# Sort keys as 16-bit integer rows in the ordering stage of a four-layer graph network

**Profiler page.** The page is one execution under the profiler, slowest core; times in us unless marked ns, Lnnn a source line. Parts: engine busy times, 40 slices in busy tenths (PEclk is TensorE's granted clock), DMA queues, the critical chain, the costliest instruction groups (busy, mean ns, idle before and its releaser), DMA issues. The chain is left out here.

```text
span 11174.6 us, 317325 instructions
## 1 busy us (share of the span) xinstructions
PE 8588.3 (77%) x97527; PEld 6963.3 (62%) x97675; DVE 8220.2 (74%) x17003; ACT 4504.9 (40%) x8976; POOL 1358.2 (12%) x1625
## 2 busy tenths in 40 slices
PE   6144667886888755899994888788899959949996
PEld 5132224664777644899993556433799956648886
DVE  7498777777999866666666666566788877788887
ACT  0021001112666411566663333476677746613333
POOL 0010000110000000566560000000000002200000
PEclk9855555555999855999997999899999979979998
DMA  1100000000444311333333998677455510000000
GB/s 39 13 0 11 4 4 9 11 11 25 160 162 162 123 36 33 116 125 122 123 123 119 306 311 309 226 239 237 133 145 145 145 48 5 5 3 3 3 3 13
DMA packets 617095, 1065.01 MB, mean 95 GB/s; under 512 B 132197, under 2 KB 226381, under 8 KB 617018
## 3 DMA queue, kind: packets, MB, share of 16 engines
q1 hardware_dynamic: 487514, 890.86, 25.3%
q10 hardware_dynamic: 121152, 162.43, 3.9%
q0 software_dynamic: 8352, 10.85, 0.3%
HBM read 869.33 MB, written 194.56 MB: 95 GB/s over the span
## 5 line engine op out<-in xcount | busy, mean ns | idle before, releaser
L2453 POOL TENSOR_TENSOR acc<-acc,m_sum 128x544 f32<-128x544 f32 (+1 forms) x637 | 810.4, 1272 | 1235.3 <-ACT m_sum L2420 1195.0
L2317 DVE TENSOR_TENSOR m_msg<-m_vps,m_msg 128x512 f32<-128x512 f32 (+1 forms) x637 | 427.4, 671 | 414.3 <-PE m_vps L2358 376.5
L2382 PE MATMUL m_sps<-m_msg,m_oh 128*128 128x136 f32 x4900 | 697.3, 286 | 0.0
L2572 DVE BATCH_NORM_STATS2 stats<-t_es 128x512 f32 (+1 forms) x637 | 429.2, 674 | 357.2 <-ACT t_es L2607 351.6
L2780 PE MATMUL u_sps<-u_r,u_oh 128*128 128x128 f32 x4900 | 655.9, 276 | 24.3 <-ACT u_r L2738 24.3
L1429 PE MATMUL sp_out_x<-x,sp_adj_x 128*128 128x128 f32 x4802 | 672.8, 284 | 0.0
L2585 PE MATMUL t_eps<-t_oht,p_parts 128*128 128x512 bf16 x1764 | 486.6, 381 | 237.9 <-DVE t_oht L1495 225.2
L1413 PE MATMUL sp_aps_x<-sp_ohw_x,sp_oh_x 128*128 128x128 bf16 x7350 | 537.4, 221 | 166.1 <-DVE sp_ohw_x L1380 166.0
L2022 PE MATMUL s_qps<-q_parts,s_oht 128*128 128x128 bf16 x7203 | 511.4, 220 | 199.2 <-DVE s_oht L1495 146.8
L2764 PE MATMUL u_zps<-fcs,u_a 128*128 128x128 f32 x4916 | 655.3, 276 | 6.7 <-ACT u_a L2732 6.7
L2663 PE MATMUL g_z<-g_a,fcT 128*128 128x512 f32 (+1 forms) x1274 | 596.7, 600 | 79.9 <-ACT g_a L2651 69.7
(11 more groups left out here) (587 smaller groups left out, 20571.0 us busy)
## 6 DMA issues: line engine op xcount, KB each, us to landing
u_e<-e_tiles SPq DMA_DIRECT2D x591, 256.0 KB, 2.8
e_tiles<-t_es ACTq DMA_DIRECT2D x588, 256.0 KB, 5.4
g_e<-e_tiles SPq DMA_DIRECT2D x588, 256.0 KB, 3.4
s_rows<-bucket_rows SPq DMA_DIRECT2D x148, 768.0 KB, 4.1
m_rows<-bucket_rows SPq DMA_DIRECT2D x148, 768.0 KB, 4.1
t_rows<-bucket_rows SPq DMA_DIRECT2D x148, 768.0 KB, 7.0
s_rows<-bucket_rows SPq DMA_DIRECT2D x49, 896.0 KB, 5.0
m_rows<-bucket_rows SPq DMA_DIRECT2D x49, 896.0 KB, 5.1
```

The lines of the kernel that those rows point to most:

```text
L2382: last = nc.tensor.matmul(sps[x][:, at:at + M], oh[x][:, j * P:(j + 1) * P], msg[x][:, j * M:(j + 1) * M], start=True, stop=True)
L2453: nc.gpsimd.tensor_tensor(at, at, sums[x][:, 0:n * M], ALU.add).then_inc(added, 1)
L2572: nc.vector.bn_stats(stats[:, bass.ds(w * (NQ * 6) + q * 6, 6)], es[x][:, 0:B.held(q) * P]).then_inc(stat[x], 1)
```

**Starting point.**

- time, median of 3 runs: 11173.09 us (11170.17 to 11174.3)
- the profiled execution: its time: 11176.15 us
- its span: 11174.6 us
- mean granted clock of TensorE, share of full speed: 0.838
- TensorE matmul busy: 8588.3 us (77%)
- VectorE busy: 8220.2 us (74%)
- ScalarE busy: 4504.9 us (40%)
- fill stage, first to last matmul into `bf_acc`: 1017.1 to 1771.0 us
- ordering stage, first to last compare: 1790.5 to 2651.8 us

**Task.**

```python
N, E = 6250, 100000
edge_index = jnp.stack([src, dst])          # random nodes, int32
x = _layernorm(x + _L0_gnn_ref(x, edge_index, ...), axis=-1)              # softmax attention over a node's edges
x = _layernorm(x + _L1_gnn_ref(x, src, dst, ...), axis=-1)                # edge network, mean over dst
x = _layernorm(x + _L2_gnn_ref(x, edge_index, edge_weight1, ...), axis=-1)  # normalised graph convolution
x = _layernorm(x + _L3_gnn_ref(x, edge_index, edge_weight, ...), axis=-1)   # weighted sum, then two dense layers
```

**Change tried.** The fill stage now also makes the keys: ScalarE computes 128 times the node's number plus the slot's number, TensorE transposes the result, ScalarE writes it as 16-bit integers, and a DMA stores one row of 50 x 128 keys for each window. The ordering stage loads that row onto all 128 partitions, two windows in buffers. The compare reads this row and the slot's own key, which is now a 16-bit integer written twice side by side. The spread matmuls, the selection matrix and their waits are gone; the ring has three buffers (four where one would be left over), and the one-hot follows the compare by two steps.

```diff
 phase_bucket_fill
@@ tensor, at the end of a window
                     nc.tensor.matmul(acc[:, :], zero_b[:, 0:P], zero_b[:, :], start=False, stop=True).then_inc(win_done, 1)
+                    pe.wait_ge(order_made, w + 1)
+                    pe.wait_ge(keys_out, w + 1)
+                    nc.tensor.matmul(turned_keys[0:NT, :], order[:, :], k["ident"][:, :], start=True, stop=True).then_inc(keys_turned, 1)
@@ scalar
                     act.wait_ge(win_done, w + 1)
+                    act.wait_ge(keys_turned, w + 1)
+                    nc.scalar.activation(order[:, :], acc[:, 0:NT], ACT.Relu, bias=k["iota_p"][:, 0:1], scale=float(P)).then_inc(order_made, 1)
                     act.wait_ge(stored, w * 16 + 16)
                     nc.scalar.copy(lst[:, :], acc[:, :]).then_inc(listed, 1)
+                    act.wait_ge(keys_turned, w + 2)
+                    act.wait_ge(keys_stored, w * 16 + 16)
+                    nc.scalar.copy(keys[:, :], turned_keys[0:NT, :]).then_inc(keys_out, 1)
@@ sync
                     sp.dma_start(B.raw[bass.ds(w * P, P), :], lst[:, :]).then_inc(stored, 16)
+                    sp.wait_ge(keys_out, w + 2)
+                    sp.sem_inc(store_go, 1)
+                    sp.dma_start(B.keys[bass.ds(w, 1), :].rearrange("o (t e) -> (o t) e", e=P), keys[:, :]).then_inc(keys_stored, 16)
...
 phase_bucket_sort
-    R = Ring(NQ, 2)
+    R, LAG = Ring(NQ, 3, True), 2
-        srow, sel = sb("bs_srow", P, BF16, AT + 1), sb("bs_sel", AT * P, BF16, AT + 1)
-        shift, one, slot, key = sb("bs_shift", P, BF16), sb("bs_one", 1, BF16), sb("bs_slot", 1), sb("bs_key", AT)
+        krow, key = sb("bs_krow", 2 * AT * P, I16), sb("bs_key", 2 * 2 * AT, I16)
@@ sync
+                    sp.wait_ge(keys_free, w + 1)
+                    sp.sem_inc(raw_go, 1)
+                    sp.dma_start(krow[:, bass.ds((w & 1) * (AT * P), AT * P)], B.keys[bass.ds(w, 1), :].broadcast_to([P, AT * P])).then_inc(keys_in, 16)
                     sp.wait_ge(raw_in, w * 16 + 16)
+                    sp.wait_ge(keys_in, w * 16 + 16)
@@ tensor
-                    nc.tensor.matmul(stp[0:AT, :], lin[:, bass.ds(half, AT)], k["ident_b"][:, :], start=True, stop=True).then_inc(turned, 1)
-                    for q in range(NQ + 2):
+                    for q in range(NQ + LAG):
                         if q < NQ:
...
-                                last = nc.tensor.matmul(dps[r][:, j * P:(j + 1) * P], sel[:, t * P:(t + 1) * P], srow[:, :],
-                                                        start=True, stop=True)
-                            last.then_inc(d_made[r], 1)
...
@@ scalar
-                    nc.scalar.copy(srow[0:AT, :], stp[0:AT, :]).then_inc(srow_set, 1)
@@ vector
-                c.go(nc.vector.memset(sel[:, :], 1.0))
-                c.go(nc.vector.tensor_copy(sel[0:AT, :].rearrange("p (t v) -> p t v", v=P),
-                                           k["ident_b"][0:AT, 0:AT].unsqueeze(2).broadcast_to([AT, AT, P])))
...
-                    nc.vector.tensor_scalar(key[:, :], lin[:, bass.ds(half, AT)], slot[:, 0:1], None, ALU.add).then_inc(keyed, 1)
+                    KW, keys_at = 2 * AT, (w & 1) * (AT * P)
+                    twice = key[:, bass.ds((w & 1) * KW, KW)]
+                    nc.vector.tensor_scalar(twice.rearrange("p (t d) -> p t d", d=2), lin[:, bass.ds(half, AT)].unsqueeze(2).broadcast_to([P, AT, 2]),
+                                            float(P), k["iota_p"][:, 0:1], ALU.mult, ALU.add).then_inc(keyed, 1)
+                    dve.wait_ge(keys_in, w * 16 + 16)
                     dve.wait_ge(keyed, w + 1)
-                    for q in range(NQ + 1):
+                    for q in range(NQ + LAG):
                         if q < NQ:
...
-                            nc.vector.tensor_tensor(lt[r][:, 0:n * P].rearrange("p (j e) -> p j e", j=n),
-                                                    dps[r][:, 0:n * P].rearrange("p (j e) -> p j e", j=n),
-                                                    key[:, q * G:q * G + n].unsqueeze(2).broadcast_to([P, n, P]), ALU.is_gt
-                                                    ).then_inc(l_made[r], 1)
+                            nc.vector.tensor_tensor(lt[r][:, 0:n * P].rearrange("p (j e d) -> p j e d", j=n, d=2),
+                                                    krow[:, bass.ds(keys_at + q * GE, n * P)].rearrange("p (j e d) -> p j e d", j=n, d=2),
+                                                    key[:, bass.ds((w & 1) * KW + q * G * 2, n * 2)].rearrange("p (j d) -> p j d", d=2).unsqueeze(2)
+                                                    .broadcast_to([P, n, P // 2, 2]), ALU.is_gt).then_inc(l_made[r], 1)
...
+                    dve.wait_ge(l_made[R.slot(last_q)], R.before(w, last_q) + 2)
+                    dve.sem_inc(keys_free, 1)
```

More of the change, by code:

```diff
@@ L19 @@
 I32 = mybir.dt.int32
+I16 = mybir.dt.int16
 U32 = mybir.dt.uint32
@@ L838, in __init__ @@
         self.rows, self.ends = dram("rows", [self.WM, 2 * self.NT * P], BF16), dram("ends", [self.WM * P, self.NT], BF16)
+        self.keys = dram("keys", [self.WM, self.AT * P], I16)
         self.mask = dram("mask", [self.WM, self.NT * P], F32)
@@ L1202, in phase_bucket_fill @@
         lst = sb("bf_lst", FQ * NT, BF16)
+        order, turned_keys, keys = sb("bf_order", NT), ps("bf_turned", P), sb("bf_keys", P, I16, NT)
+        order_made, keys_turned, keys_out, keys_stored = (sem("bf_" + x) for x in ("order_made", "keys_turned", "keys_out", "keys_stored"))
         ready, key_set, tile_made, spread_made, filled, win_done, listed, stored, keyed, store_go = (
@@ L1251, in _ @@
                 pe.wait_ge(ready, 2)
+                pe.sem_inc(keys_turned, 1)
                 with pe.Fori(0, nw) as w:
@@ L1270, in _ @@
                 act.sem_inc(listed, 1)
+                act.sem_inc(keys_out, 1)
                 with act.Fori(0, nw) as w:
                     act.wait_ge(win_done, w + 1)
+                    act.wait_ge(keys_turned, w + 1)
+                    nc.scalar.activation(order[:, :], acc[:, 0:NT], ACT.Relu, bias=k["iota_p"][:, 0:1], scale=float(P)).then_inc(order_made, 1)
                     act.wait_ge(stored, w * 16 + 16)
                     nc.scalar.copy(lst[:, :], acc[:, :]).then_inc(listed, 1)
+                    act.wait_ge(keys_turned, w + 2)
+                    act.wait_ge(keys_stored, w * 16 + 16)
+                    nc.scalar.copy(keys[:, :], turned_keys[0:NT, :]).then_inc(keys_out, 1)
             @block.sync
@@ L1279, in _ @@
                 sp.sem_inc(stored, 16)
+                sp.sem_inc(keys_stored, 16)
                 with sp.Fori(0, nw) as w:
@@ L1283, in _ @@
                     sp.dma_start(B.raw[bass.ds(w * P, P), :], lst[:, :]).then_inc(stored, 16)
+                    sp.wait_ge(keys_out, w + 2)
+                    sp.sem_inc(store_go, 1)
+                    sp.dma_start(B.keys[bass.ds(w, 1), :].rearrange("o (t e) -> (o t) e", e=P), keys[:, :]).then_inc(keys_stored, 16)
                 sp.wait_ge(stored, nw * 16 + 16)
+                sp.wait_ge(keys_stored, nw * 16 + 16)
                 sp.sem_inc(store_go, 1)
@@ L1508, in phase_bucket_sort @@
         lin = sb("bs_lin", 2 * RC, BF16)
-        srow, sel = sb("bs_srow", P, BF16, AT + 1), sb("bs_sel", AT * P, BF16, AT + 1)
-        shift, one, slot, key = sb("bs_shift", P, BF16), sb("bs_one", 1, BF16), sb("bs_slot", 1), sb("bs_key", AT)
+        krow, key = sb("bs_krow", 2 * AT * P, I16), sb("bs_key", 2 * 2 * AT, I16)
+        shift, one = sb("bs_shift", P, BF16), sb("bs_one", 1, BF16)
         lt = [sb(f"bs_lt{r}", GE, BF16) for r in range(R.size)]
@@ L1516, in phase_bucket_sort @@
         rows, mask = sb("bs_rows", P, BF16, 2 * NT), sb("bs_mask", P, F32, NT)
-        stp, rtp, nps = ps("bs_stp", P), ps("bs_rtp", P, BF16), ps("bs_nps", NT)
+        rtp, nps = ps("bs_rtp", P, BF16), ps("bs_nps", NT)
         rps = [ps(f"bs_rps{r}", G) for r in range(R.size)]
-        dps = [ps(f"bs_dps{r}", GE) for r in range(R.size)]
         sps = ps("bs_sps", B.cols)
-        raw_in, stored = sem("bs_raw_in", own=True), sem("bs_stored", own=True)
-        step, ready, raw_free, raw_go, turned, srow_set, window_done, sd_set, rows_turned, rows_set, ends_set, mask_set, lst_set, out_go, kept, keyed = (
-            sem("bs_" + x) for x in ("step", "ready", "raw_free", "raw_go", "turned", "srow_set", "window_done", "sd_set", "rows_turned",
+        raw_in, keys_in, stored = sem("bs_raw_in", own=True), sem("bs_keys_in", own=True), sem("bs_stored", own=True)
+        step, ready, raw_free, raw_go, keys_free, sd_set, rows_turned, rows_set, ends_set, mask_set, lst_set, out_go, kept, keyed = (
+            sem("bs_" + x) for x in ("step", "ready", "raw_free", "raw_go", "keys_free", "sd_set", "rows_turned",
                                      "rows_set", "ends_set", "mask_set", "lst_set", "out_go", "kept", "keyed"))
```

(54 more changed lines are left out.)

**After the run.** The edit saved 2.2% of the run time.

The changed kernel took 10924.2 us (median of 4 runs, 10918.87 to 10928.65), beside 11171.63 us (4 runs) for the kernel before: a ratio of 0.9778, 95% interval 0.9761 to 0.9795, or 247 us less. The profiled execution took 10926.52 us with a span of 10925.0 us. The forecast of 10940 us (10880 to 11040) held.

What follows compares the result with a forecast made beforehand. VectorE was taken to set the ordering stage's pace; from 11173 us, 255 us saved on compares and waits and 20 us added in the fill stage gave about 10940 us, range 10880 to 11040.

Steps and rivals of the forecast that it cites:

- The compare was priced at the one-hot's 0.34 us: Ordering stage, VectorE: the 16-bit compare holds the engine 0.34 us instead of 0.61, saving 3.2 us a window.
- The wait for the spread rows: Ordering stage: VectorE's wait for TensorE's spread rows, 2.0 us a window, goes with the spread matmuls.
- the sum: Ordering stage: 3.2 us from compares plus 2.0 us of wait, 5.2 us a window, about 255 us over 49 windows.
- The load of the key row: Ordering stage: 1600 KB a window takes about 9 us, under a 12.3 us window, and hides, fetched a window ahead.
- The way to the slower side: Ordering stage: broadcast reads at 80 GB/s take 20.5 us, each window 3 us longer, about 11340 us; slower had chance 0.05.
- The first load: Ordering stage's start: the first key row load costs about what the table of ones and zeros (5.39 us fill) gives back.
- The fill stage was to lose 20 us: Fill stage, between windows: another ScalarE step and a transpose add some 0.4 us each time, 20 us in all.

**Why the prediction was right.**

The main cause of the 247 us is the ordering stage, whose 49 windows went from 861.3 to 607.0 us. Three things had to come together there, each shown by taking it away alone from the changed kernel. With the slot's key read once and repeated, instead of as an adjacent pair of 16-bit values, the compare took 681 instead of 418 ns and the stage lost 140.5 us again. With the spread matmuls left on TensorE it lost 81 us. With the old ring (two buffers, and the one-hot one step behind the compare) it lost 93.6 us. These losses don't add up to the gain, since each uncovers another limit of the same step: VectorE's own 0.94 us, TensorE's 0.85 us, or the way from compare to ranks to one-hot, against the 0.67 us of the changed kernel. As a split that does add up: the faster compare is 140.5 us, with all else as changed, and the rest of the change, with the slow compare kept, is 861.3 - 747.5 = 113.8 us.

- **The compare was priced at the one-hot's 0.34 us, since all operands are then 16-bit and in pairs.** That is what the changed kernel shows: 0.34 us to the one-hot, 0.67 us a step. The price a window was a little high, 3.2 us against 140.5 / 49 = 2.9 us. Some of it stays at a window's end, where the last one-hots wait for ranks, 21.8 / 49 = 0.44 us a window, against 0.24 us (11.9 us in all) with the slow compare.
- **The wait for the spread rows, 2.0 us a window, was to go with the spread matmuls.** With the slow compare kept, the other parts of the change give 113.8 / 49 = 2.3 us a window. The reason was incomplete, and this is the step that missed: removing the waits was counted, the longer ring wasn't; the sum set compares and one-hots back to back without asking what brings the ranks in time. With the old ring, 237 of the 637 one-hots wait for ranks, 74.5 us in all, against 80 and 21.8 us in the changed kernel, and nearly 94 us of the gain go. So this term came out by a step that the sum did not count. The two sizes also cancelled by luck: 5.2 us a window were forecast for both together, and 254.3 / 49 = 5.2 us were measured, with the compare too high and the rest too low.
- **The load of the key row was to hide, at some 9 us a window.** It lands in 6.9 us, 1600 KB or 237 GB/s, in a window of 12.4 us (607.0 / 49), and only the first compare of all waits for it, 5.3 us. The way to the slower side, broadcast reads at a supposed 80 GB/s, didn't occur.
- **The first load was to cost what the selection table (the ones and zeros that spread the keys) gives back.** It cost less: the seam between the stages became 5.2 us shorter, from 19.5 to 14.3 us. With the spread matmuls left in, and so the table filled, beside the load of the row, the seam took 20.4 us, only 0.9 us more than before the change.
- **The fill stage was to lose 20 us.** It lost 23.1 us; with the key making alone put into the kernel before, that kernel became 23 us slower (ratio 1.0021, 1.0012 to 1.003). VectorE's lead of two groups doesn't cover the step: its wait for TensorE rose from 27.5 to 62.9 us.

Together these stretches gave 236.4 us (254.3 + 5.2 - 23.1), and 235 were forecast. Of the rest of the two traces' difference 1.2 us lie ahead of the fill stage and 12.0 us behind the last compare, in stages that the change doesn't touch. These aren't explained, and the forecast had no term for them: in all six kernels profiled, with the same instructions there, the stretch behind the last compare lasts from 8511 to 8550 us, with no relation to what was changed.

Left open is what a longer ring alone would have given the kernel before. There a step took 1.17 us on average: two steps took the 2.34 us from the compare at 2199.91 us to this one, and each such pair had one wait for the spread rows.

```profile
2202.25 0.69 DVE L1667 TENSOR_TENSOR bs_lt<-bs_dps,bs_key 128x512 bf16<-128x512 f32 x1 [0.36 <-PE bs_dps L1581]
```

That is longer than either VectorE's 0.94 us or TensorE's 0.85 us by itself, so part of it was probably the two engines waiting for each other across two buffers. It was not tried.

**What to carry to other kernels.**

A broadcast operand in a compare of two tensors can cost a good part of the speed: storing it twice side by side in 16 bits, and broadcasting the pair, took a 128x512 compare from 681 to 418 ns. When two engines share a step at nearly equal load, speeding up one brings only the distance to the other and to the latency between them: here steps of 0.85 us (TensorE) and 0.81 us (the way to the ranks, with the old ring) stood behind VectorE's 0.94 us. Ask for all three ahead of the edit, and lengthen the ring when the step shrinks to the latency. Idle DMA engines can take over a spread from TensorE: with the load started a window ahead, only the first of 49 windows waited for it.

**What was not expected of the hardware.**

The small stores of the ordering stage land later beside the broadcast load. The list's store (65 KB) in the kernel before, in that kernel with the key making alone, and then the stores in the changed kernel, with the key row on the way:

```profile
bucket_lists<-bs_lst POOLq DMA_DIRECT2D x49, 65.0 KB, 1.9
```

```profile
bucket_lists<-bs_lst POOLq DMA_DIRECT2D x49, 65.0 KB, 2.0
```

```profile
bucket_lists<-bs_lst POOLq DMA_DIRECT2D x49, 65.0 KB, 5.3
bucket_rows<-bs_rows POOLq DMA_DIRECT2D x49, 26.0 KB, 4.9
bucket_mask<-bs_mask POOLq DMA_DIRECT2D x49, 26.0 KB, 4.4
```

The other three kernels that load the key row have 5.3 to 5.4 us for the list too, so it goes with the load, and not with the pace of the stage, which differs among them. The stores are off the path here: ScalarE's step that has to wait for them (`bs_sd`) was released by TensorE's placements each time. And the granted clock of TensorE says little in these two stages. In the changed kernel it is 0.50 (1.2 GHz) in the fill stage and from 1850 to 2350 us; with the key not doubled it is 1.00 (2.4 GHz) in both. Yet the fill stage, where the two have the same instructions, took 777.0 and 777.1 us, and a placement matmul of the ordering stage 187 ns on average in either, so the clock doesn't account for the difference between those two kernels. Over the whole program, too, the four runs of the changed kernel had mean granted clocks of 0.828 (10926.52 and 10921.89 us) and 0.937 (10928.65 and 10918.87 us), with no gain in time at the higher.
